# Eight weight pieces rounded by TensorE in PSUM in place of VectorE and GpSimd

### Which function is being tuned?

```python
def fp4_quant_dequant(x):                       # blocks of 16 along the last dim
    scale = max(max(abs(xb)) / 6.0, 1e-12)
    idx = searchsorted([.25, .75, 1.25, 1.75, 2.5, 3.5, 5.0], abs(xb / scale))
    return [0, .5, 1, 1.5, 2, 3, 4, 6][idx] * sign(xb) * scale

x = x + xattn(layernorm(x), ctx)                # DFT, top 4 lags, softmax, Wo
x = x + attn(layernorm(x))                      # qq/|qq| * sum(kk/|kk| * vv), W_out
n = layernorm(x)
h = silu(fq(n) @ fq(w_gate).T) * (fq(n) @ fq(w_up).T)
x = x + fq(h) @ fq(w_down).T                    # fq = fp4_quant_dequant
```

### What does the change do?

Pieces 0, 3, 4, 6, 8, 10, 11 and 14 are now rounded by TensorE: ScalarE copies ("lays") the divided piece into `va` (F) behind matmuls of zeros that opened the accumulation group once, ScalarE makes the bf16 magic number in SBUF (A, B), and TensorE adds it to `va` and subtracts it again with an identity and its negative (Q). For pieces 0, 4 and 11 VectorE scales straight out of `va` (W); for the other five ScalarE copies back (also Q) and GpSimd scales. GpSimd rounds 4 pieces, VectorE 5. The bf16 tile has two buffers, `raw` 10 in place of 11, and the order strings, the loads and the fills are new.

```diff
-NRAW = 11
+NRAW = 10
-POOL_ROUND = (0, 3, 5, 9, 13)
+POOL_ROUND = (1, 5, 9, 13)
+PE_ROUND = (0, 3, 4, 6, 8, 10, 11, 14)
+ACT_LAID = (0, 3, 4, 6, 8, 10, 11, 14)
+DVE_SCALE = (0, 4, 11)
+BEND_ORDER = """
+    F0 A2 F3 F4 F6 A7 F8 F10 a0 F11 A12 A15 F14 a1 a2 A16
+"""
 LOADS = """
-    piece0 piece1 ctx piece2 early piece3 x rows wk wq late wv piece4 piece5 piece6 wo piece7 wvv wkk piece8
-    piece9 wqq piece10 piece11 piece12 wout piece13 piece14 piece15 piece16
+    piece0 ctx early x piece1 piece2 rows piece3 wk wq piece4 late wv piece5 piece6 wo piece7 piece8 wqq piece9
+    piece10 wkk piece11 wvv wout piece12 piece13 piece14 piece15 piece16
 """
 DVE_ORDER = """
...
-    norm4 norm5 R11 C10 V10 aT S8 T8 z statsc0 statsc1 R12 lnc0 lnc1 lnc2 S10 lnc3 T10 lnc4 lnc5 lnc6 r0 c0 v0
-    n0 C11 V11 s0 d0 m0 R13 C12 C13 V12 V13 S11 R14 T11 R15 C14 V14 S12 C15 T12 R16 V15 S14 T14 u0 r1 C16 c1 v1
-    n1 u1 r2 V16 s1 d1 m1 c2 v2 S15 T15 n2 S16 T16 s2 d2 m2 out
+    norm5 V10 kv C11 aT R12 R13 z statsc0 statsc1 V11 lnc0 lnc1 lnc2 lnc3 lnc4 lnc5 lnc6 r0 c0 v0 n0 s0 d0 m0
+    C12 V12 C13 V13 R14 C14 V14 W11 R15 R16 C15 V15 S12 T12 S15 T15 C16 V16 u0 r1 c1 v1 n1 u1 r2 c2 v2 n2 s1 d1
+    m1 s2 d2 m2 S16 T16 out
 """
 POOL_ORDER = """
-    N0 N1 N2 S0 T0 W0 N3 W1 W2 S3 N4 T3 N5 W3 N6 W4 S5 N7 T5 W5 N8 W6 N9 N10 W7 S9 W8 T9 W9 N11 W10 N12 N13 W11
-    N14 S13 T13 W12 W13 N15 W14 N16 W15 W16
+    N0 N1 N2 S1 N3 T1 W1 W2 N4 N5 W3 N6 S5 T5 W5 N7 N8 W6 N9 W7 N10 S9 T9 N11 W8 W9 W10 N12 N13 N14 N15 S13 W12
+    T13 W13 W14 W15 N16 W16
 """
...
+                elif st == "F":
+                    once.wait_ge(s["pool_norm"], i + 1)
+                    once.wait_ge(s["pe_opened"], 1)
+                    if (st, i) in owner_before:
+                        name, value = bends_free((st, i))
+                        once.wait_ge(s[name], value)
+                    copy(va[:, 0:piece_width(i)], piece(i)).then_inc(s["act_laid"], 1)
+                elif st == "Q":
+                    once.wait_ge(s["pe_whole"], by_pe(i))
+                    act.activation(piece(i), va[:, 0:piece_width(i)], ACT.Copy, scale=-1.0)\
+                        .then_inc(s["act_whole"], 1)
...
+                elif st == "W":
+                    once.wait_ge(s["pe_whole"], by_pe(i))
+                    dst, src, by = scaled_to(i), blocks(bend), spread(sc, nb, QB)
+                    if i < NGU:
+                        dst, src, by = (turned_round(ap) for ap in (dst, src, by))
+                    dve.scalar_tensor_tensor(dst, src, -1.0, by, ALU.mult, ALU.mult).then_inc(s["dve_w"], 1)
...
+            if ACT_LAID:
+                once.wait_ge(s["pool_idle"], 1)
+                for a in range(0, JOB, P):
+                    ins = pe.matmul(va[:, a:a + P], idle[:, :], idle[:, :], start=a % 512 == 0, stop=False,
+                                    skip_group_check=True)
+                ins.then_inc(s["pe_opened"], 1)
...
+                elif st == "Q":
+                    once.wait_ge(s["act_grid_p"], in_sbuf.index(i) + 1)
+                    once.wait_ge(s["act_identb"], 2)
+                    if i in ACT_LAID:
+                        once.wait_ge(s["act_laid"], sum(v <= i for v in ACT_LAID))
...
+                    for a in range(0, piece_width(i), 512):
+                        part = slice(a, a + 512)
...
+                        for n in range(2):
+                            ins = pe.matmul(va[:, part], identb[:, n, :], magic(i)[:, part], start=False,
+                                            stop=n == 1 and i not in ACT_LAID, skip_group_check=i in ACT_LAID)
+                    ins.then_inc(s["pe_whole"], 1)
```

More of the change, by code:

```diff
@@ L139 @@
 """
 PE_ORDER = """
[L143 to L147, removed]
+    fill1@0 ctx@0 pair0@1 fill2@2 y0@2 Q0 xdft@3 fill3@4 k@4 fill4@0 q@0 ks@1 fill5@3 corr@3 v@4 wT@1 Q3 ab@0
@@ L148 @@
+    fill6@3 ot0@3 ot1 y1 Q4 pair1@4 fill7@1 fill8@1 xT@1 y2 qq@0 Q6 qT@3 kk@4 fill9@1 norm@1 vv@2 fill10@3 kvT@3
+    Q8 z@4 fill11@0 fill12@0 pair2@0 Q10 fill13@1 fill14@1 fill15@1 fill16@1 xq0@1 xq1@2 Q11 gu0@0 gu1@1 gu2@2
+    gu3@3 Q14 t0@4 t1@0 t2@1 t3@2 t4@4 t5@0 t6@1 t7@3 t8@2 t9@4 hT0@0 hT1@1 dn0@3 dn3 dn1 dn2 t10@2 dn4 dn5
 """
 WARM = {
[L152 to L177, removed]
+    1: (16, None, 0),
@@ L178 @@
+    2: (17, None, 0),
+    3: (5, None, 0),
+    4: (3, None, 0),
+    5: (11, None, 0),
+    6: (5, None, 0),
+    7: (4, None, 0),
+    8: (9, 'dve_var', 2),
+    9: (7, None, 0),
+    10: (4, None, 0),
+    11: (5, None, 0),
+    12: (3, 'dve_x2', 1),
+    13: (5, None, 0),
+    14: (7, 'dve_xn', 2),
+    15: (7, 'dve_norm_x', 1),
+    16: (4, 'dve_round_x', 1),
 }
 ACT_ORDER = """
-    A0 B0 A1 ctx sd0 warmexp xn k A2 xdft ks A3 B3 v lags exp warmsqrt wT ot A4 A5 B5 sd1 A6 xT x0 kk sq0 A7 qq
@@ L182 @@
-    sq1 qT root A8 A9 B9 A10 sd2 warmsilu x1 a0 A11 xq0 xq1 A12 A13 B13 A14 g0 g1 t0 t1 t2 a1 t3 t4 t5 A15 hT0
-    t6 t7 A16 a2 t8 t9 hT1 t10
+    identb ctx sd0 warmexp F0 A0 B0 xn A1 xdft B1 A2 k F3 ks A3 B3 lags exp warmsqrt v wT Q3 F4 ot A4 A5 B4 B5
+    A6 sd1 B6 xT x0 F6 qq Q6 A7 qT kk sq0 sq1 A8 root F8 A9 B8 B9 Q8 F10 A10 B10 sd2 warmsilu x1 Q10 a0 A11 F11
+    B11 xq0 xq1 A12 A13 B13 A14 B14 A15 F14 g0 g1 Q14 t0 t1 t2 t3 a1 t4 t5 t6 a2 t7 t8 hT0 t9 hT1 A16 t10
 """
 DVE_ORDER = """
-    R0 C0 V0 R1 C1 V1 R2 C2 V2 statsa0 statsa1 R3 lna0 lna1 S1 lna3 lna2 lna4 lna5 lna6 T1 C3 V3 S2 T2 prod0
@@ L188 @@
-    prod1 spec0 spec1 R4 C4 topk0 topk1 topk2 V4 topk3 topk4 topk5 R5 o0 o1 R6 C5 C6 V5 V6 R7 statsb0 statsb1 S4
-    lnb0 lnb1 T4 lnb3 lnb2 lnb4 lnb5 lnb6 C7 V7 S6 T6 R8 C8 V8 R9 kv R10 S7 T7 norm1 C9 V9 norm0 norm2 norm3
-    norm4 norm5 R11 C10 V10 aT S8 T8 z statsc0 statsc1 R12 lnc0 lnc1 lnc2 S10 lnc3 T10 lnc4 lnc5 lnc6 r0 c0 v0
-    n0 C11 V11 s0 d0 m0 R13 C12 C13 V12 V13 S11 R14 T11 R15 C14 V14 S12 C15 T12 R16 V15 S14 T14 u0 r1 C16 c1 v1
-    n1 u1 r2 V16 s1 d1 m1 c2 v2 S15 T15 n2 S16 T16 s2 d2 m2 out
+    R0 C0 statsa0 statsa1 V0 lna0 lna1 lna2 lna3 lna4 R1 C1 V1 lna5 lna6 R2 C2 V2 W0 R3 C3 V3 S2 T2 R4 prod0 C4
@@ L193 @@
+    prod1 spec0 spec1 V4 topk0 topk1 topk2 topk3 topk4 topk5 R5 C5 V5 o0 o1 R6 C6 V6 R7 statsb0 statsb1 R8 C7
+    lnb0 lnb1 V7 lnb3 lnb2 lnb4 lnb5 lnb6 W4 C8 V8 R9 C9 V9 R10 R11 S7 T7 C10 norm1 norm0 norm2 norm3 norm4
+    norm5 V10 kv C11 aT R12 R13 z statsc0 statsc1 V11 lnc0 lnc1 lnc2 lnc3 lnc4 lnc5 lnc6 r0 c0 v0 n0 s0 d0 m0
+    C12 V12 C13 V13 R14 C14 V14 W11 R15 R16 C15 V15 S12 T12 S15 T15 C16 V16 u0 r1 c1 v1 n1 u1 r2 c2 v2 n2 s1 d1
+    m1 s2 d2 m2 S16 T16 out
 """
 POOL_ORDER = """
-    N0 N1 N2 S0 T0 W0 N3 W1 W2 S3 N4 T3 N5 W3 N6 W4 S5 N7 T5 W5 N8 W6 N9 N10 W7 S9 W8 T9 W9 N11 W10 N12 N13 W11
@@ L266, in perceiver_layer @@
         rcp = sb("rcp", [P, NI, PCOLS])
-        vb = sb("vb", [P, JOB], BF16)
+        vb = sb("vb", [P, 2, JOB], BF16)
+        identb = sb("identb", [P, 2, P], BF16)
         warm = sb("warm", [P, 4])
@@ L321, in perceiver_layer @@
             act_sq act_root act_qT act_x2 act_xq act_silu act_hT act_bend act_bend_p act_grid_p act_wt
+            act_identb act_whole pe_whole pe_opened act_laid dve_w
             dve dve_stats dve_var dve_nmr dve_xn dve_prod dve_pbd dve_negm dve_hits dve_wsh dve_o dve_kv dve_norm dve_rkind
@@ L331, in perceiver_layer @@
         placed = banks_of(PE_ORDER)
+        downs = [key for key in stages(PE_ORDER) if key[0] == "dn"]
         def bank(*key):
@@ L357, in blocks, with by_pe, by_vector, by_act @@
             return ap.rearrange("p (b e) -> p b e", e=QB)
-        def by_vector(u):
-            return sum(v not in POOL_ROUND for v in range(u + 1))
         def by_pool(u):
             return sum(v in POOL_ROUND for v in range(u + 1))
[L367 to L371, removed]
+        def by_pe(u):
+            return sum(v in PE_ROUND for v in range(u + 1))
+        def by_vector(u):
+            return sum(v not in POOL_ROUND and v not in PE_ROUND for v in range(u + 1))
+        def by_act(u):
+            return sum(v in PE_ROUND and v not in DVE_SCALE for v in range(u + 1))
+        in_sbuf = [u for u in range(NU) if u in POOL_ROUND or u in PE_ROUND]
+        def magic(u):
+            return vb[:, in_sbuf.index(u) % 2, 0:piece_width(u)]
+        def magic_free(u):
+            return ("pool_round", by_pool(u)) if u in POOL_ROUND else ("pe_whole", by_pe(u))
+        def scaled(u):
+            if u in DVE_SCALE:
+                return "dve_w", sum(v in DVE_SCALE for v in range(u + 1))
+            return "pool_w", sum(v not in DVE_SCALE for v in range(u + 1))
+        def scaled_to(u):
+            if u < NGU:
+                return wgu[:, :, u * PCOLS:(u + 1) * PCOLS].rearrange("p e c -> p c e")
+            return blocks(piece(u))
+        def turned_round(ap):
+            return ap.rearrange("p c e -> p e c")
+        owners = list(stages(BEND_ORDER))
+        owner_before = dict(zip(owners[1:], owners))
+        bends = [key for key in stages(ACT_ORDER) if key in owners and key[0] in "Aa"]
+        def bends_free(key):
```

(76 more changed lines are left out.)

### Where does the old version spend its time?

The page is one execution under the profiler, slowest core; times in us unless marked ns, Lnnn a source line. Parts: engine busy times, 40 slices in busy tenths (PEclk is TensorE's granted clock), DMA queues, the critical chain, the costliest instruction groups (busy, mean ns, idle before and its releaser), DMA issues.

```text
span 109.9 us, 2391 instructions; the slowest of 8 cores (105.9 to 109.9 us)
## 1 busy us (share of the span) xinstructions
PE 98.6 (90%) x996; PEld 79.1 (72%) x996; DVE 81.1 (74%) x150; ACT 45.9 (42%) x74; POOL 84.9 (77%) x50
## 2 busy tenths in 40 slices
PE   6921999999996799999999999997999979999990
PEld 6911969675596689655899699997676739996650
DVE  0395727726999999999899599899999429698401
ACT  5005706259160465342535614234383041974250
POOL 1058699595969399999999999899999999706400
PEclk9996555999999999999999999999579888888888
DMA  3999999999999999999960000000000000000001
GB/s 97 270 251 320 332 307 315 350 334 352 330 315 359 288 362 336 352 331 339 333 245 2 3 0 0 6 0 6 0 0 6 0 6 0 0 0 0 6 0 48
DMA packets 4334, 18.13 MB, mean 165 GB/s; under 512 B 482, under 2 KB 994, under 8 KB 3298
## 3 DMA queue, kind: packets, MB, share of 16 engines
q1 hardware_dynamic: 4324, 17.98, 50.0%
HBM read 17.85 MB, written 0.13 MB: 164 GB/s over the span
## 4 chain that ended last, share of the span: by engine, by line
PE 79%; DMA 7%; DVE 6%; ACT 2%; SPq 1%; issue 1%; DVEq 0%
PE pool L836 32%; PE pool L805 12%; PE pool L950 11%; DMA early_sb<-in_early 7%; PE pool L985 6%; PE pool L973 5%; PE pool L797 4%; PE pool L934 2%; PE pool L812 2%; DVE wsh L720 2%; SPq L390 1%; PE pool L891 1%; DVE small L553 1%; PE pool L879 1%; DVE prod L681 1%
## 5 line engine op out<-in xcount | busy, mean ns | idle before, releaser
L836 PE MATMUL pool<-idle 128*128 128x128 f32 x322 | 45.0, 302 | 1.8 <-POOL lags L406 1.0
L836 PEld LDWEIGHTS pool<-idle 128*128 128x128 f32 x322 | 42.4, 214 | 3.6 <-issue 1.2
L410 POOL TENSOR_TENSOR raw<-raw,rcp 128x1024 f32<-128x1024 f32 (+1 forms) x17 | 32.0, 1883 | 11.5 <-DVE rcp L585 11.4
L553 DVE TENSOR_REDUCE small<-raw 128x64 f32<-128x1024 f32 (+1 forms) x17 | 20.0, 1177 | 5.8 <-DMA raw<-in_w_gate_up 5.8
L428 POOL TENSOR_TENSOR wgu<-raw,scl 128x1024 f32<-128x1024 f32 x11 | 22.1, 2012 | 1.4 <-DVE raw L563 1.2
L559 DVE SCALAR_TENSOR_TENSOR raw<-va,raw 128x1024 f32<-128x1024 f32 (+1 forms) x12 | 14.0, 1163 | 3.4 <-ACT va L520 3.2
L520 ACT ACTIVATE va<-raw 128x1024 f32<-128x1024 f32 (+1 forms) x12 | 11.9, 992 | 9.1 <-POOL raw L410 5.2
L563 DVE SCALAR_TENSOR_TENSOR raw<-va,raw 128x1024 f32<-128x1024 f32 (+1 forms) x12 | 14.1, 1178 | 0.2
L428 POOL TENSOR_TENSOR raw<-raw,scl 128x1024 f32<-128x1024 f32 (+1 forms) x6 | 10.7, 1787 | 4.5 <-DVE raw L563 4.5
L950 PE MATMUL pool<-wgu,xqT 32*64 32x352 f32 x256 | 12.3, 549 | 0.8 <-ACT xqT L436 0.8
L950 PEld LDWEIGHTS pool<-wgu,xqT 32*64 32x64 f32 x256 | 8.1, 157 | 4.4 <-issue 1.2
(11 more groups left out here) (129 smaller groups left out, 98.8 us busy)
## 6 DMA issues: line engine op xcount, KB each, us to landing
raw<-in_w_gate_up SPq DMA_DIRECT2D x11, 512.0 KB, 18.7
raw<-in_w_down SPq DMA_DIRECT2D x5, 512.0 KB, 23.6
w_first<-in_Wk SPq DMA_DIRECT2D x1, 1024.0 KB, 11.7
w_first<-in_Wq SPq DMA_DIRECT2D x1, 1024.0 KB, 14.3
w_first<-in_Wv SPq DMA_DIRECT2D x1, 1024.0 KB, 17.1
wo<-in_Wo SPq DMA_DIRECT2D x1, 1024.0 KB, 21.8
wvv<-in_Wvv SPq DMA_DIRECT2D x1, 1024.0 KB, 24.9
wkk<-in_Wkk SPq DMA_DIRECT2D x1, 1024.0 KB, 24.9
```

The costliest lines, as they stand in the source:

```text
L410: pool.tensor_tensor(blocks(piece(i)), blocks(piece(i)), per_block(rcp[:, i % NI, :], i), ALU.mult).then_inc(s["pool_norm"], 1)
L553: return mark(dve.tensor_reduce(dst, blocks(data), AX_X, ALU.max, apply_absolute_value=True))
L836: pe.matmul(pool5[:, b, 0:P], idle[:, :], idle[:, :], start=True, stop=True)
```

### How long did it take before?

| what | value |
|---|---|
| time, median of 3 (lowest to highest) | 111.56 us (110.84 to 111.92) |
| the profiled execution's own time; its span (slowest core) | 112.14 us; 109.9 us |
| spans of the 8 cores | 105.9 to 109.9 us |
| busy: PE, DVE, ACT, POOL | 98.6, 81.1, 45.9, 84.9 us |
| fills (L836) busy on PE | 45.0 us |
| DMA bytes, GB/s over the span | 18.13 MB, 165 |

### What happened to the run time?

Run time went down by 8.1%.

The changed kernel takes 102.83 us (median, 102.08 to 103.16) where the kernel before takes 111.74 us (110.84 to 112.31): a ratio of 0.9195, 95% interval 0.9015 to 0.9375. In some executions the cores of one die run at a lower granted clock and the time is longer: the ratios with intervals leave these out, the medians don't, and the trace of the run with two added VectorE passes is of such an execution.

The account below looks back on a forecast made before the run. The prediction took VectorE's latency chain and GpSimd's list of passes, meeting at the gate/up product, to bound the kernel. It summed 111.6 - 7 (earlier product) - 2 (behind it) = 102.6 us, range 98 to 108.

Parts of the forecast that it names:

- Both lists bind, and one alone would gain under 2 us: VectorE's latency chain and GpSimd's passes meet at the gate/up product; shortening one engine alone gains under 2 us.
- The product starts 7 us earlier: Gate/up product, which began at 77.03 us, starts 7 us earlier because both VectorE and GpSimd have less work ahead.
- GpSimd's last gate/up piece near 67 us, from 8.3 us less work: Ahead of the gate/up product GpSimd loses one rounding and two scalings, 8.3 us; last piece done near 67, not 75.2 us.
- I take back 2 us for ScalarE's small delays: ScalarE's about 21 us of added work delays small steps of the chain ahead of the gate/up product: 2 us deducted.
- About 2 us more behind the product: Behind the gate/up product, roundings mostly leave VectorE's way and GpSimd's last scaling, ended at 103 us, comes earlier: about 2 us.
- The sum: Whole kernel: 111.6 us less 7 us up to the gate/up product and 2 us behind it gives 102.6 us.
- The other side: ScalarE's 21 us and the shared PSUM tile put 1 us waits into most chain steps; ends at 113 us; slower chance 0.07.

Follow-up runs that it names:

- new start alone: Kernel before with only the changed kernel's head: early and x loaded sooner, first layer norm ahead of piece 1, more fills; 109.78 us, ratio 0.9913.

### Why was the prediction right, and which terms were off?

**Main cause.** The gain of 8.9 us has two parts. The larger, about 6 us, is that the lists of VectorE and GpSimd, which meet at the gate/up product, both became shorter, because TensorE and ScalarE took over the rounding of eight pieces and VectorE scales three of them straight from PSUM. With four of the pieces given back to VectorE the changed kernel took 110.6 us, and with the three scalings given back to GpSimd 109.3 us, against 102.8 us: either alone returns most of the gain although all new orders and loads stay. These two prices are upper bounds, since in both runs TensorE waited more, and its clock fell to half for 3 to 7 us at a time on most or all cores. The smaller part, about 2.5 us (1.5 to 3.7 us, by the times of the old kernel that it is set against), is TensorE's clock at the start: with only 20 more matmuls of zeros at its head the old kernel took 109.1 us.

**"Both lists bind, and one alone would gain under 2 us": borne out.** With one of the two lists made longer again, the kernel was no faster (110.6 and 109.3 us) than the old kernel with the clock at the start cured (109.1 us). From the other side, one further 2 us pass on GpSimd in the changed kernel cost 1.5 us, and two further passes on VectorE (which took 4.2 us) moved the product by 3.1 us on the two cores whose clock did not fall and cost the kernel 4.1 us.

**"The product starts 7 us earlier": 7.2 us between the two traced cores, but 5.5 us on a core that was late in neither.** The step that failed is the reading of one core as if it stood for all. The trace of before is of core 5, whose span was 109.9 us where six cores had 105.9 to 106.7 us. About 2.3 us of its 77.0 us came from TensorE: idle for 4.5 us while the first table loaded, then at 1.2 GHz until about 19 us. The windows of two cores side by side would have shown that term; the prediction didn't have it. This agrees with the Trainium skill, page "TensorE: Matmul & The Clock Gate", section "HAM oscillation — how this bites in real kernels", which describes a wait for data that drops the engine to half rate, so that the next work starts cold.

**"GpSimd's last gate/up piece near 67 us, from 8.3 us less work": 68.5 us between the traced cores, and only 4.6 us earlier on core 0 (72.9 to 68.3 us).** The work did go, but waits took 3.7 us of it back. On VectorE the statistics of the first layer norm now stand ahead of the reciprocal of the first piece, so on core 1 GpSimd began its first pass at 9.23 us, where core 5 of the kernel before began at 6.64 us. On core 0 it began 1.7 us later and waited 2.1 us more between its passes up to that piece (6.8 in place of 4.7 us).

**"I take back 2 us for ScalarE's small delays": not measured as such.** TensorE rounds piece 11 (1.0 us) between the turned tokens and the product, but on core 0 this costs about 0.1 us: the product starts 0.9 us behind the turned tokens in place of 0.8 us, as TensorE had waited there for ScalarE's copy of the tokens before. ScalarE is busy for 65.5 us and its steps are 7% of the chain that ended last.

**"About 2 us more behind the product": 0.8 us.** On core 0 the time from the product's end to the last addition went from 18.0 to 17.1 us. The roundings are out of VectorE's way, but GpSimd has no idle time there. Its scaling of the last but one piece ends at 87.7 us, its two transposes follow, and the transposes of h stand behind them in TensorE's list, as this timeline of core 0 shows:

```profile
87.83 1.25 PE L1040 MATMUL pool<-early_sb,raw 128*128 128x128 f32 x8 [0.65 <-POOL raw L461]
88.90 0.70 PE L1024 MATMUL pool<-early_sb,h_sb 128*128 128x128 f32 x4
```

**The sum** of 7 and 2 us came out within 0.3 us of the measured time by luck. Between the two traced cores the product starts 7.2 us earlier, is itself 1.4 us shorter and is followed by 1.2 us less. But 2.3 us of the first and the whole of the second are the low clock of core 5 in the kernel before (the second fall, to 0.50 from 77 to 81 us, stretched the product to 12.3 us; on core 0 it took 10.8 us before and 10.9 us after). Core 0 gained 5.5 and 0.8 us. **The other side**, that ScalarE's 21 us and the shared PSUM tile would eat the gain, did not happen. ScalarE did get 19.6 us more work, and VectorE's first rounding passes wait 4.0 us for it in all, beside 3.2 us before.

What stays open: how the 6 us divide between the two engines, and how much of it is neither's. TensorE's list was changed too: in the kernel before the product with W_out began 1.5 us after its input was ready, behind matmuls of zeros, and VectorE waited 1.16 us for it, where in the changed kernel it waits at most 0.2 us on any core. No run put that list, the order of the later loads or the tail back by itself; it is only shown that they do not bring the gain without the shorter lists.

### What carries over to other kernels?

Where two engines' fixed lists meet at one product, taking work from one of them can gain only up to where the other stands; take it from both, and count with each pass the slot that it frees as well as its time. Before a sum is built on the slowest core's trace, put that core's windows beside those of a usual one: a late core may hold a cause of its own, here mostly cured by 20 idle matmuls. Where matmuls of zeros fill a wait, look whether they outlast it: ahead of one product they did by 1.5 us. Moving a start earlier gained nothing here, where the next steps wait for loads: 5.5 us gained at the first layer norm were 0.1 us at the second.

### What did the runs show of the hardware that was not expected?

A VectorE pass whose operands both lie in SBUF can be held up by a GpSimd pass until that ends. With two passes added to VectorE's list of the changed kernel, the first of the two added passes began at 58.40 us on core 0, while GpSimd ran from 58.12 to 60.26 us, and took 2.94 us; the second, with GpSimd idle, took 1.23 us. The rounding passes of the kernel, which read one operand from PSUM, take 1.16 to 1.23 us beside a busy GpSimd. A tiny step of the attention in the changed kernel is long in the same way (timelines of VectorE and GpSimd, core 1):

```profile
51.57 0.16 DVE L806 SCALAR_TENSOR_TENSOR inv_norm<-small,rhon 128x2 f32<-128x2 f32 x1
51.77 2.09 DVE L810 TENSOR_SCALAR rkind<-early_sb,inv_norm 128x2 f32<-128x2 f32 x1
...
49.95 1.93 POOL L446 TENSOR_TENSOR raw<-raw,rcp 128x1024 f32<-128x1024 f32 x1
51.84 1.99 POOL L461 TENSOR_TENSOR wgu<-raw,scl 128x1024 f32<-128x1024 f32 x1
```

256 numbers took 2.09 us, to the end of GpSimd's pass, and this wait of 1.9 us lies in the chain that ended last. On core 0 the same step took 0.79 us, again to the end of the GpSimd pass beside it (52.3 us). The Trainium skill, page "SBUF — State Buffer", section "Who interferes with whom", states that a VectorE instruction with two SBUF inputs contends with a GpSimd instruction that reads SBUF, that one in a mode that uses two ports contends with GpSimd too, and that the one that issued later then blocks fully. The 2.94 against 1.23 us agree with the first of these. No run here tells which mode the small step used, so that it waited for the same reason is not shown.

TensorE's clock fell to its lower level in many places of these runs, each behind idle time of TensorE. The wait was not always long, and the cores of one run differ. Some of these places:

| run | idle ahead of it | at 0.50 | cores |
|---|---|---|---|
| kernel before | 4.4 to 6.0 us (first table) | from 7 to 10 us on, for 6 to 10 us | all |
| kernel before | 0.75 us | 77 to 81 us | core 5 |
| 20 more matmuls at the start | 1.08 us | 24 to 28 us | core 4 |
| new start alone | 1.5 us | 18 to 21 us | core 0 |
| two VectorE passes added | 2.7 to 3.0 us | from 64 to 66 us on, for 4 to 7 us | six of 8 |
| three scalings given back | 4.8 to 5.3 us | from 86 to 89 us on, for 3 to 7 us | all |

With the two added VectorE passes cores 3 and 0 had the same gap of 3.0 us; core 3 fell to 0.50 and core 0 stayed at 1.00. In the kernel before, core 0 had the same wait of 0.77 us ahead of the product as core 5 and did not fall. The same program loses 1.5 to 3 us on some cores and nothing on others.
